# An early-fusion attention layer: query and key packs issued by GpSimd instead of SyncE

## What was changed

The packs of the steady part are issued by GpSimd, at four places in its order of work. SyncE keeps the packs of batch 0, except the second key pack. The first batch's packs count on semaphores of their own, so TensorE and ScalarE wait on one or the other. One pack still is six transfers, of the same slices.

```diff
--- before.py
+++ after.py
@@ -284,6 +284,8 @@
         patches_in, index_in, gathered = (sem(x) for x in ("patches_in", "index_in", "gathered"))
         q_in = [[sem(f"q_in{g}_{half}") for half in range(2)] for g in range(UNITS)]
         k_in = [sem(f"k_in{g}") for g in range(UNITS)]
+        first_q_in = [[sem(f"first_q_in{g}_{half}") for half in range(2)] for g in range(UNITS)]
+        first_k_in = sem("first_k_in")
         shifted_in = [sem(f"shifted_in{i}") for i in range(SHIFT_RING)]
 
         result_stored = sem("result_stored")
@@ -349,7 +351,7 @@
                 sp.wait_ge(third_part, count(b, 2, 2))
                 alone(sp)
                 at = slice(0, HALF_Q) if half == 0 else slice(HALF_Q, SEQ)
-                load_pack(q_pack[g], parts[SPLIT_Q], Q_PARTS, g, at, q_in[g][half])
+                load_pack(q_pack[g], parts[SPLIT_Q], Q_PARTS, g, at, first_q_in[g][half])
 
             def load_k(b, g):
                 if (used := count(b, SLOTS_B, SLOTS_U * (g - 1))) is not None:
@@ -357,7 +359,7 @@
                     alone(sp)
                 sp.wait_ge(third_part, count(b, 2, 3))
                 alone(sp)
-                load_pack(k_pack[g], parts[SPLIT_K], K_PARTS, g, slice(0, SEQ), k_in[g])
+                load_pack(k_pack[g], parts[SPLIT_K], K_PARTS, g, slice(0, SEQ), first_k_in)
 
             def load_shifted(b, k):
 
@@ -396,28 +398,18 @@
                 for s in range(SLOTS):
                     if Q_PARTS[s] == part:
                         sp.dma_start(q_pack[0][s * DH:(s + 1) * DH, :, 0:HALF_Q],
-                                     parts[SPLIT_Q][0:GROUP * DH, part, 0:HALF_Q]).then_inc(q_in[0][0], 16)
+                                     parts[SPLIT_Q][0:GROUP * DH, part, 0:HALF_Q]).then_inc(first_q_in[0][0], 16)
             load_q(0, 0, 1)
             load_q(0, 1, 0)
             load_k(0, 0)
             for k in range(SHIFT_RING - 1):
                 load_shifted(0, k)
+            load_q(0, 1, 1)
 
             def batch(b):
                 for k in range(STEPS_B):
                     if exists(b, (k + SHIFT_RING - 1) // STEPS, UNITS):
                         load_shifted(b, k + SHIFT_RING - 1)
-                    if k == 0:
-                        load_q(b, 1, 1)
-                    if k == 1:
-                        load_k(b, 1)
-                    if k == 3 and exists(b + 1):
-                        load_q(b + 1, 0, 0)
-                    if k == 6 and exists(b + 1):
-                        load_q(b + 1, 0, 1)
-                    if k == 9 and exists(b + 1):
-                        load_q(b + 1, 1, 0)
-                        load_k(b + 1, 0)
 
             batch(0)
             with sp.Fori(1, BATCH - 2) as b:
@@ -448,6 +440,31 @@
                         h[IMG // TILES:, j, :], None, io["table"],
                         bass.IndirectOffsetOnAxis(ap=index[:, j:j + 1], axis=0),
                     ).then_inc(gathered, 16)
+
+            def load_pack(dst, src, parts_of, g, at, arrived):
+
+                for s, part in enumerate(parts_of):
+                    pool.dma_start(dst[s * DH:(s + 1) * DH, :, at], src[g * GROUP * DH:(g + 1) * GROUP * DH, part, at]
+                                 ).then_inc(arrived, 16)
+
+            def load_q(b, g, half):
+
+                used_by = SLOTS_U * (g - UNITS) + SLOTS_U // 2 * (half + 1)
+                if (used := count(b, SLOTS_B, used_by)) is not None:
+                    pool.wait_ge(key_scored, used)
+                    alone(pool)
+                pool.wait_ge(third_part, count(b, 2, 2))
+                alone(pool)
+                at = slice(0, HALF_Q) if half == 0 else slice(HALF_Q, SEQ)
+                load_pack(q_pack[g], parts[SPLIT_Q], Q_PARTS, g, at, q_in[g][half])
+
+            def load_k(b, g):
+                if (used := count(b, SLOTS_B, SLOTS_U * (g - 1))) is not None:
+                    pool.wait_ge(key_scored, used)
+                    alone(pool)
+                pool.wait_ge(third_part, count(b, 2, 3))
+                alone(pool)
+                load_pack(k_pack[g], parts[SPLIT_K], K_PARTS, g, slice(0, SEQ), k_in[g])
 
             def gather(b):
                 ask_rows(b)
@@ -552,6 +569,9 @@
 
             def batch(b):
                 before, next_, after = exists(b - 1), exists(b + 1), exists(b + 2)
+                if not (isinstance(b, int) and b == 0):
+                    load_q(b, 1, 1)
+                load_k(b, 1)
                 if before:
                     add_bias(b - 1)
                 move_h(b)
@@ -561,12 +581,16 @@
                     gather(b + 2)
                 if next_:
                     split(b + 1, SPLIT_Q)
+                    load_q(b + 1, 0, 0)
                 spread_v(b, 1)
                 if before:
                     fin_center(b - 1)
                     fin_normalize(b - 1)
                 if next_:
+                    load_q(b + 1, 0, 1)
                     split(b + 1, SPLIT_K)
+                    load_k(b + 1, 0)
+                    load_q(b + 1, 1, 0)
                 if after:
                     center(b + 2)
                     normalize(b + 2)
@@ -698,7 +722,11 @@
 
                 g, t, hh = n // SLOTS_U % UNITS, n // GROUP % STEPS, n % GROUP
                 if t in (0, STEPS // 2) and hh == 0:
-                    pe.wait_ge(q_in[g][t // (STEPS // 2)], count(b, 16 * SLOTS, 16 * SLOTS * (n // SLOTS_B + 1)))
+                    half = t // (STEPS // 2)
+                    if (arrived := count(b, 16 * SLOTS, 16 * SLOTS * (n // SLOTS_B))) is not None:
+                        pe.wait_ge(q_in[g][half], arrived)
+                    else:
+                        pe.wait_ge(first_q_in[g][half], 16 * SLOTS)
                 if (used := count(b, SLOTS_B, n - before)) is not None:
                     pe.wait_ge(pos_read, used)
                 rows = rows_of(t)
@@ -710,7 +738,11 @@
             def score_keys(b, n):
                 g, t, hh = n // SLOTS_U, n // GROUP % STEPS, n % GROUP
                 if t == 0 and hh == 0:
-                    pe.wait_ge(k_in[g], count(b, 16 * SLOTS, 16 * SLOTS))
+
+                    if (arrived := count(b, 16 * SLOTS, 16 * SLOTS * g)) is not None:
+                        pe.wait_ge(k_in[g], arrived)
+                    else:
+                        pe.wait_ge(first_k_in, 16 * SLOTS)
                 if (used := count(b, SLOTS_B, n)) is not None:
                     pe.wait_ge(summed, used)
                 rows = rows_of(t)
@@ -893,10 +925,15 @@
 
             def first(b, t):
 
-                if (used := count(b, 16 * SLOTS, 0)) is not None:
-                    for packed in (q_in[0] + q_in[1], k_in)[t]:
+                if (used := count(b, 16 * SLOTS, -16 * SLOTS)) is not None:
+                    for packed in (q_in[0] + q_in[1], k_in[0:1])[t]:
                         act.wait_ge(packed, used)
-                elif t == SPLIT_K:
+                elif isinstance(b, int) and b == 1:
+                    for packed in (first_q_in[0] + first_q_in[1], [first_k_in])[t]:
+                        act.wait_ge(packed, 16 * SLOTS)
+                if t == SPLIT_K and (used := count(b, 16 * SLOTS, 0)) is not None:
+                    act.wait_ge(k_in[1], used)
+                if t == SPLIT_K and isinstance(b, int) and b == 0:
                     act.wait_ge(pos_in, 16 * (UNITS * SLOTS + EXTRA))
                 act.wait_ge(emptied["proj"], reached("proj", b, (1, 3)[t]))
                 act.activation(parts[t][:, 0, :], (q_x, k_x)[t], ACT.Copy).then_inc(first_part, 1)
```

## What the kernel has to compute

```python
h = concatenate([patch_embedding(x), table[x_txt]], axis=1)      # 8 x 708 x 128
n = layernorm(h)
q, k, v = split_heads(n @ Wqkv)                                  # 8 heads of 16 channels
content   = einsum('bhnd,bhmd->bhnm', q + u_bias, k)
pos_score = relative_shift(einsum('bhnd,mhd->bhnm', q + v_bias, p))
attn = softmax((pos_score + content) * scale, axis=-1)
h = h + (attn @ v) @ Wproj + bproj
h = h + haar_ffn(layernorm(h))
```

## Baseline

| | |
|---|---|
| median of 3 runs | 1005.93 us (1001.33 to 1007.42) |
| profiled execution, its own time | 1007.16 us |
| its span in the trace | 1005.2 us |
| mean granted TensorE clock | 0.929 |
| busy: TensorE, VectorE, ScalarE, GpSimd | 87%, 71%, 69%, 26% |
| SyncE's data queue | 150.72 MB, 46.4% of 16 engines' span |
| ScalarE's data queue | 130.70 MB, 36.9% |
| GpSimd's data queue | 9.97 MB, 3.6% |

### One profiled run, no edit

The page is one execution under the profiler, slowest core; times in us unless marked ns, Lnnn a source line. Parts: engine busy times, 40 slices in busy tenths (PEclk is TensorE's granted clock), DMA queues, the critical chain, the costliest instruction groups (busy, mean ns, idle before and its releaser), DMA issues.

```text
span 1005.2 us, 20964 instructions
## 1 busy us (share of the span) xinstructions
PE 872.7 (87%) x7026; PEld 555.6 (55%) x7026; DVE 717.0 (71%) x1395; ACT 692.1 (69%) x992; POOL 257.9 (26%) x207
## 2 busy tenths in 40 slices
PE   3659898989979999899979999799999998999854
PEld 2425555655646556565656566465666655565533
DVE  4237677877757877588757888488787876788651
ACT  2458677877758787587857877587877877776521
POOL 6434013422152212522143312512130210201012
PEclk9669899998979999799989999799998989999995
DMA  4599999998989979899889999899799988999300
GB/s 130 147 361 358 346 338 336 348 350 285 285 300 342 344 277 323 270 347 355 260 293 315 357 319 280 287 344 349 275 329 308 336 293 262 383 351 331 98 16 14
DMA packets 130437, 292.61 MB, mean 291 GB/s; under 512 B 15754, under 2 KB 35832, under 8 KB 130352
## 3 DMA queue, kind: packets, MB, share of 16 engines
q1 hardware_dynamic: 73776, 150.72, 46.4%
q10 hardware_dynamic: 49152, 130.70, 36.9%
q0 software_dynamic: 7424, 9.97, 3.6%
HBM read 139.12 MB, written 133.58 MB: 271 GB/s over the span
## 4 chain that ended last, share of the span: by engine, by line
PE 62%; DVE 12%; issue 8%; DMA 8%; ACT 8%; POOL 1%; SPq 1%; ACTq 0%; DVEq 0%; POOLq 0%
PE ps_turn L730 18%; PE ps_out L745 11%; PE ps_key L718 10%; PE ps_pos L706 9%; DVE s_shifted L1210 7%; DMA s_shifted<-scratch_raw 6%; ACT s_raw L941 2%; PE ps_side L682 2%; PE ps_side L635 2%; PE ps_side L692 2%; ACT s_probs_t L961 1%; PE ps_side L642 1%; DVE s_shifted L1214 1%; ACT s_hidden L932 1%; PE ps_side L653 1%
## 5 line engine op out<-in xcount | busy, mean ns | idle before, releaser
L1210 DVE CUSTOM_DVE_ANT_0 s_shifted<-ps_key,s_shifted 128x708 f32<-128x708 f32 (+1 forms) x384 | 342.8, 893 | 184.7 <-PE ps_key L718 168.3
L961 ACT ACTIVATE s_probs_t<-ps_turn 118x768 f32<-118x768 f32 (+1 forms) x384 | 292.3, 761 | 111.6 <-PE ps_turn L730 103.0
L941 ACT ACTIVATE s_raw<-ps_pos 128x708 f32<-128x708 f32 (+1 forms) x375 | 285.7, 762 | 97.2 <-PE ps_pos L706 89.4
L730 PE MATMUL ps_turn<-s_ident,s_shifted 128*118 128x128 f32 (+1 forms) x2304 | 310.3, 273 | 14.0 <-ACT s_probs_t L961 11.1
L730 PEld LDWEIGHTS ps_turn<-s_ident,s_shifted 128*118 128x118 f32 (+1 forms) x2304 | 265.6, 142 | 60.2 <-issue 23.4
L1214 DVE TENSOR_SCALAR s_shifted<-s_shifted,s_top 128x708 f32<-128x708 f32 (+1 forms) x384 | 258.9, 674 | 13.7
L706 PE MATMUL ps_pos<-s_pos_pack,s_q_pack 99*128 99x354 bf16 (+1 forms) x750 | 187.6, 333 | 38.4 <-issue 21.6
L718 PE MATMUL ps_key<-s_k_pack,s_q_pack 96*128 96x354 bf16 (+1 forms) x768 | 189.2, 329 | 22.2 <-DVE s_top L1210 21.5
L745 PE MATMUL ps_out<-s_probs_t,s_v_ones 118*32 118x256 f32 (+1 forms) x2304 | 177.4, 382 | 0.6 <-ACT s_probs_t L961 0.6
L706 PEld LDWEIGHTS ps_pos<-s_pos_pack,s_q_pack 99*128 99x128 bf16 (+1 forms) x750 | 61.1, 106 | 120.8 <-issue 80.8
L718 PEld LDWEIGHTS ps_key<-s_k_pack,s_q_pack 96*128 96x128 bf16 (+1 forms) x768 | 71.5, 103 | 89.0 <-DVE s_top L1210 45.1
(11 more groups left out here) (157 smaller groups left out, 671.1 us busy)
## 6 DMA issues: line engine op xcount, KB each, us to landing
scratch_raw<-s_raw ACTq DMA_DIRECT2D x160, 709.0 KB, 7.5
s_shifted<-scratch_raw SPq DMA_DIRECT2D x80, 1416.0 KB, 10.9
scratch_raw<-s_raw ACTq DMA_DIRECT2D x32, 443.1 KB, 6.4
s_shifted<-scratch_raw SPq DMA_DIRECT2D x16, 885.0 KB
s_k_pack<-s_parts SPq DMA_DIRECT2D x96, 88.5 KB, 7.1
s_patches<-patches POOLq DMA_DIRECT2D x8, 588.0 KB, 5.5
s_q_pack<-s_parts SPq DMA_DIRECT2D x96, 48.0 KB, 5.6
s_q_pack<-s_parts SPq DMA_DIRECT2D x96, 40.5 KB, 7.5
```

The costliest lines, as they stand in the source:

```text
L730: last = pe.transpose(tiles3(ps_turn, ROWS)[0:TP, j // 3, j % 3, 0:rows], shifted[n // GROUP % SHIFT_RING][0:rows, hh, j * TP:(j + 1) * TP ...
L941: act.activation(raw[w % RAW_RING][0:rows, hh, 1:SEQ + 1].rearrange("p (a n) -> p a n", a=2), bank[0:rows, :, 0:HALF], ACT.Copy).then_inc( ...
L961: act.activation(probs_t[m % 2][0:TP, hh, :, at:at + rows].rearrange("p (a b) n -> p a b n", a=2), tiles3(ps_turn, ROWS)[0:TP, :, :, 0:row ...
L1210: dve.tensor_tensor_reduce(out=both, in0=ps_key[0:rows, :, 0:HALF], in1=both, scale=1.0, scalar=-3.0e38, op0=ALU.add, op1=ALU.max, accum_o ...
```

## Forecast, written ahead of the run

TensorE was taken to set the pace, busy for 87% of the span. The sum was 1005.9 - 2 + 0 = about 1004 us, expected between 993 and 1015, with 0.69 for within 1%.

## On the chip

New time over old: 1.0111, so slower.

| | before | after |
|---|---|---|
| median | 1004.06 us (4 runs, 1001.33 to 1007.42) | 1014.94 us (4 runs, 1013.07 to 1018.39) |
| ratio after to before | | 1.0111, 95% interval 1.0065 to 1.0157 |
| profiled execution, its own time; span | 1007.16; 1005.2 us | 1018.39; 1016.8 us |
| VectorE's last sum of scores starts at | 963.3 us | 961.7 us |
| GpSimd's last store is issued at | 999.82 us | 1003.19 us |

The kernel became 1.1% slower, by about 11 us. The steady part did not: the last of the 384 sums on VectorE starts 1.6 us earlier than before. What grew lies behind it. Ratios compare executions in the faster of the two states that executions on this chip fall into.

The account below looks back on a forecast made before the run.

Parts of the forecast that it names:

- gain of 2 us: VectorE's 9.8 us of waits for shifted blocks: 2 us, spent behind packs in SyncE's queue, would be freed.
- 4.7 us a pack: GpSimd's added work: six issues at 0.79 us each make 4.7 us for one pack.
- + 0: Term for added cost in the sum: the packs fit GpSimd's idle time, so nothing of TensorE's work is delayed.
- the 0.79 us taken: Price of one pack issue on GpSimd, taken from what the store of the result took to issue.
- the narrowest place: GpSimd before the centring of the finished rows: 6.69 us idle, where one pack of 4.7 us would still fit.
- The way to a slower end: Issues of 2 us make the centring 5.3 us late, about 1043 us; slower by over 1% had chance 0.17.
- both packs at the head of a batch: On GpSimd before the query split: two packs cost 9.5 us and fit into 12.51 us of idle time.

## Review

### Why the prediction was wrong: the end of the program was not in the sum

**The outcome.** Forecast was no change, 1004 us, with a gain of 2 us and nothing added. Measured was a kernel 1.1% slower, 1014.94 against 1004.06 us, 11 us. The main cause is the drain that GpSimd does when the program ends. It took 1.79 us before the change and 9.95 us after it, with every other engine done and the last store landed, so its 8.2 us go straight into the time. That this is the main cause is shown, not argued: with one drain put into a stretch of 42.5 us in the last batch in which GpSimd had nothing to do, the changed kernel's final drain took 0.22 us and its time was 0.9984 of before (0.9957 to 1.0010); with a gather at the same place in place of the drain the final drain took 10.03 us and the time was 1.0121 of before (1.0060 to 1.0182).

**The step that failed.** The prediction priced what the change adds as issues that stand in GpSimd's order of work, 4.7 us a pack, and compared them with GpSimd's idle time. The list of added work was short by one item: what GpSimd's issues leave for its last drain. In the sum it stood inside a "+ 0"; measured, it is +8.2 us. The trace of before had it in sight, as 1.79 us behind the last store's landing, on the only engine that was still at work; the prediction never looked behind the last store.

**The steps that held.** An issue costs GpSimd 0.548 us, less than the 0.79 us taken:

```profile
L447 POOL DMA_DIRECT2D s_q_pack<-s_parts x168 | 90.9, 548 | 19.4 <-PE ps_key L750 10.5
```

Before the centring of the finished rows, which the prediction took for the narrowest place, 2.69 us of idle time were left, where its price would have left 2.0. TensorE waited for no pack of the steady part; its one wait for a pack is in the first batch, 4.8 us after and 4.4 us before. The way to a slower end that the prediction named (issues of 2 us that make the centring late) did not happen.

**A step that held only in part.** That both packs at the head of a batch fit ahead of the query split was read from one loop batch with 12.51 us of idle time. After the change that batch has 1.09 us left there, not the 3 us that the prediction's price leaves: the issues cost less, but GpSimd's wait for the gathers' index grew from 2.06 to 6.81 us in that batch. So the query split, not the centring, is the narrowest place. In the first batch of the loop the room was 4.77 us, less than the 9.5 us that were to go in, and there GpSimd reached the split 6.3 us after ScalarE's part was done. It cost nothing that the trace shows: the next centring started at 215.41 us, against 215.49 before.

**The gain of 2 us.** It was taken from the 9.8 us for which VectorE waited on shifted loads, as the part spent behind packs in one queue. That wait is 10.4 us after the change (13.9 and 14.0 us with the early drain and with the gather), so no such part is seen. The last sum on VectorE started 1.6 us earlier, but no run tells this from the spread between executions.

**What is left over.** The drain's growth is 8.2 of the 11 us; the interval of the ratio (6.5 to 15.8 us) holds that alone. In the profiled execution a further 5.0 us lie between the last sum and the last store, where TensorE was granted 0.56 of its clock against 0.71 before, that is, a larger share of the stretch at 1.2 instead of 2.4 GHz. With the early drain the same stretch had 0.65 and took 37.6 us, against 36.5 before and 41.5 after; with the gather it took 40.1 us, and with all packs left on SyncE and tiny transfers added on GpSimd 39.9 us. These are single profiled executions, and whether the change has a hand in that clock is open. The clock alone does not make the loss: at a mean granted clock of 0.934 over the whole program the changed kernel took 1013.99 us in one execution, the kernel before 1003.73, 1005.14 and 1006.71 us in three. With the early drain no loss was left to explain.

**What stays open.** What the drain works off. Its length is greater the more GpSimd has issued, but not by a fixed price: 1.79 us with 24 plain transfers, 3.50 with 114, 9.95 with 282, and 3.99 with 205 of which 181 carry 64 bytes. No single count fits: 90 key issues add 19 ns each, 181 tiny ones 12 ns, 258 pack issues 32 ns. By the packets in GpSimd's queue (7424 before, 11744 with the key packs alone, 13216 with the tiny transfers, 17120 after) the key packs and the tiny transfers agree, at 0.40 and 0.38 ns for each added packet, but the change takes 0.84 ns. A gather does not clear it. Drains in seven batches take 42.5 us together, some 32 us beyond the work that was still running, where one at the end takes 9.95 us; no run shows why.

### What to carry to other kernels

When transfers are moved to GpSimd's queue, look at what follows its last instruction: its final drain is part of the time, and here it grew from 1.79 to 9.95 us. Where GpSimd has a long idle stretch late in the program, try one drain there; in this kernel it lay wholly inside the 42.5 us of idle time and brought a loss of 1.1% back to none. Read the tail of the trace, behind the last useful instruction, before a forecast of "no change".

### What the runs showed of the hardware that was not expected

The drains at the end differ by engine: 0.13 us on SyncE, 0.59 on ScalarE, 1.06 on VectorE, 3.83 on TensorE, 0.2 to 10 on GpSimd. The Trainium skill, on the page "VectorE: DVE Perf Modes", section "The DRAIN you can't avoid", calls the boilerplate drains of the preamble and postamble about 12 ns and constant. At the start of the changed kernel's trace four engines' drains took 7 to 10 ns and GpSimd's 167 ns, which is near that figure for four of the five; the drains at the end stand on a line of the kernel itself (L183, the end of its block), where the shortest took 129 ns and GpSimd's 9.95 us lie on the path.

VectorE's subtraction of the row maximum takes longer on average in the kernels where GpSimd issues more transfers. Its rows of before, then after:

```profile
L1214 DVE TENSOR_SCALAR s_shifted<-s_shifted,s_top 128x708 f32<-128x708 f32 (+1 forms) x384 | 258.9, 674 | 13.7
```

```profile
L1251 DVE TENSOR_SCALAR s_shifted<-s_shifted,s_top 128x708 f32<-128x708 f32 (+1 forms) x384 | 271.7, 707 | 13.7
```

The mean went from 674 to 707 ns, to 687 ns with the key packs alone on GpSimd and to 706 ns with the tiny transfers. From before to after that is 12.8 us of busy time in all, which the trace does not show on the path, since the last sum started no later. The median did not move (589 and 590 ns); the longest pass went from 1.98 to 3.36 us. The traces show what the long passes run beside: each one over 0.8 us (60 before, 69 after) overlaps a tensor pass or a copy of GpSimd, or a gather, and none overlaps direct issues alone. So the issues by themselves are not seen to slow it; that they move GpSimd's own passes against VectorE's is an inference that no run tests. The Trainium skill's page "DMA: Bandwidth & Descriptors", section "SWDGE vs HWDGE vs iDMA", says that GpSimd writes descriptors into SBUF, and that VectorE locks it out of that state while in a 2-port mode. No run here shows GpSimd's issues held up in that way: its stores took 745 ns to issue after the change, against 760 before.

Transfers of 64 bytes from DRAM to DRAM are not free for others: 181 of them on GpSimd's queue, for which an engine waited only once (GpSimd, 5.0 us), came with a kernel that was 6.8% slower in its fastest execution (1077.98 against 1009.14 us). The median landing of a shifted load went from 10.9 to 13.1 us, and VectorE's waiting for them from 9.8 to 71.9 us; how they do it was not tried.
